# The first layer of a factorisation network in six full tiles and a stacked remainder of 18 products

**Trace summary.** The page is one execution under the profiler, slowest core; times in us unless marked ns, Lnnn a source line. Parts: engine busy times, 40 slices in busy tenths (PEclk is TensorE's granted clock), DMA queues, the critical chain, the costliest instruction groups (busy, mean ns, idle before and its releaser), DMA issues.

```text
span 1377.5 us, 22775 instructions
## 1 busy us (share of the span) xinstructions
PE 1299.1 (94%) x6256; PEld 1070.9 (78%) x6256; DVE 1147.7 (83%) x2999; ACT 847.8 (62%) x2833; POOL 1026.8 (75%) x850
## 2 busy tenths in 40 slices
PE   0689999999999999999999999999999999999998
PEld 0577777887788777887778878887788877788887
DVE  2269999689986999779996899969997799968984
ACT  1156676566656666566665667656665667656772
POOL 7778888678876788677886788867886778845661
PEclk9899999999999999999999999999999999999999
DMA  6121221112111221113210221111211122101000
GB/s 228 35 64 48 46 73 46 30 31 63 47 47 45 37 63 40 32 45 67 52 47 19 41 64 47 48 44 30 61 40 42 45 57 61 42 13 38 6 2 0
DMA packets 100328, 64.91 MB, mean 47 GB/s; under 512 B 70821, under 2 KB 77069, under 8 KB 99525
## 3 DMA queue, kind: packets, MB, share of 16 engines
q1 hardware_dynamic: 89513, 60.70, 16.6%
q0 software_dynamic: 10688, 2.76, 2.5%
HBM read 14.02 MB, written 2.24 MB: 12 GB/s over the span
## 4 chain that ended last, share of the span: by engine, by line
PE 70%; DVE 14%; POOL 9%; issue 4%; ACT 1%; DMA 0%; POOLq 0%; DVEq 0%; ACTq 0%
PE y_act L744 23%; PE y_dve L744 22%; PE cin L735 12%; DVE parts L612 7%; PE misc L778 5%; POOL parts L381 5%; PE g_ps L768 3%; DVE z L576 3%; POOL emb_first L368 3%; DVE z L574 2%; POOL emb L368 2%; PE misc L789 1%; ACT scaled L445 1%; PE misc L799 1%; DVE z_top L640 1%
## 5 line engine op out<-in xcount | busy, mean ns | idle before, releaser
L445 ACT ACTIVATE scaled<-y_act,x_bd 128x128 f32<-128x128 f32 x2560 | 723.7, 373 | 434.9 <-PE y_act L744 421.6
L612 DVE SCALAR_TENSOR_TENSOR parts<-y_dve,x_bd,parts 128x128 f32<-128x128 f32 x2432 | 663.9, 338 | 152.2 <-PE y_dve L744 138.8
L381 POOL TENSOR_TENSOR parts<-parts,scaled 128x512 f32<-128x512 f32 x384 | 533.6, 1390 | 128.6 <-ACT scaled L445 111.3
L368 POOL DMA_INDIRECT emb<-in_tbl,ids_tile x295 | 290.5, 985 | 51.8 <-POOL parts L381 26.4
L744 PE MATMUL y_act<-w_hi,x_hi 128*128 128x512 f32 x640 | 321.1, 502 | 1.8 <-DVE x_lo L595 1.2
L744 PE MATMUL y_dve<-w_hi,x_hi 128*128 128x512 f32 (+1 forms) x640 | 287.3, 449 | 25.2 <-DVE parts L612 24.1
L735 PE MATMUL cin<-z,w 117*128 117x256 f32 (+1 forms) x896 | 267.5, 381 | 0.0
L381 POOL TENSOR_TENSOR parts<-scaled 128x512 f32<-128x512 f32 x128 | 165.1, 1290 | 129.9 <-ACT scaled L445 52.5
L744 PE MATMUL y_act<-w_hi,x_lo 128*128 128x512 f32 x640 | 252.2, 394 | 0.0
L744 PE MATMUL y_act<-w_lo,x_hi 128*128 128x512 f32 x640 | 250.5, 391 | 0.0
L744 PE MATMUL y_dve<-w_hi,x_lo 128*128 128x512 f32 (+1 forms) x640 | 244.5, 382 | 0.0
(11 more groups left out here) (91 smaller groups left out, 756.9 us busy)
## 6 DMA issues: line engine op xcount, KB each, us to landing
x_lay<-x_f SPq DMA_DIRECT2D x558, 78.0 KB
emb<-in_tbl,ids_tile POOLq DMA_INDIRECT x295
x_diag<-x_bd SPq DMA_DIRECT2D x256, 9.8 KB
g_sb<-in_w_t SPq DMA_DIRECT2D x1, 2496.0 KB, 13.0
w<-in_w_t SPq DMA_DIRECT2D x1, 2496.0 KB, 18.8
turned<-emb SPq DMA_DIRECT2D x7, 312.0 KB, 5.2
x_f<-turned SPq DMA_DIRECT2D x7, 312.0 KB
x_f<-turned SPq DMA_DIRECT2D x7, 128.0 KB
```

The source lines that it names most:

```text
L368: nc.gpsimd.indirect_dma_start(out=to[:, f * D:(f + 1) * D], out_offset=None, in_=tables[f], in_offset=bass.IndirectOffsetOnAxis(ap=indice ...
L381: nc.gpsimd.tensor_tensor(out_, a, b, ALU.add).then_inc(s_pool, 1)
L445: ins = nc.scalar.activation(to[:, k * H:(k + 1) * H], y_act[(AC * i + m) % ACT_BANKS][:, k * H:(k + 1) * H], ACT.Copy, scale=x_bd[:, i, j ...
L612: nc.vector.scalar_tensor_tensor(out=acc, in0=bank[:, k * H:(k + 1) * H], scalar=x_bd[:, i, j:j + 1], in1=acc, op0=ALU.mult, op1=ALU.add). ...
```

**Starting point.**

- time, median of 3: 1381.44 us
- profiled execution: time, span: 1379.27 us, 1377.5 us
- granted TensorE clock, mean: 0.994
- TensorE (PE) busy: 1299.1 us (94%)
- VectorE (DVE) busy: 1147.7 us (83%)
- GpSimd (POOL) busy: 1026.8 us (75%)
- ScalarE (ACT) busy: 847.8 us (62%)
- chain that ended last, by engine: PE 70%, DVE 14%, POOL 9%, issue 4%, ACT 1%
- TensorE waits for VectorE's `multiply_add`: 24.1 us in 35 waits
- TensorE waits for `x1_low`: 1.2 us in 1 wait
- layer 0 `cin<-z,w`: 896 records, mean 381 ns, two for each matmul

**Reference program.**

```python
def _cin_layer(X0, Xi, W, b):
    H = W.shape[0]
    Wr = W.reshape(H, F0_, Fi)
    return jnp.einsum('hjk,bjd,bkd->bhd', Wr, X0, Xi) + b[None, :, None]
X0 = embedded_features            # (1024, 39, 16)
Xi = X0
for W, b in Ws:                   # three layers, each 128 outputs
    Xi = _cin_layer(X0, Xi, W, b)
    res.append(Xi.sum(axis=2))
...
h = jnp.maximum(h @ W_top1 + b_top1, 0.0)
h = jnp.maximum(h @ W_top2 + b_top2, 0.0)
y = h @ W_top3
```

**Patch.** Layer 0 is cut into six tiles of 128 rows, made of 3 rotations of 39 and 11 rows with step 2, and a rest of 18 products. The rest is multiplied once for a pair by VectorE, copied twice by ScalarE into a float32r operand (`z_high`), its low part is made by VectorE (`z_low`), and high and low parts, 82 rows stacked, are one float32r matmul of 256 columns. `L0_PLACES` becomes three tiles in the first group of a pair and four in the second, where it was five and two; `x1_high` moves behind the third scaled chunk and `x1_low` behind the third `multiply_add`.

```diff
-SHIFTS = (F + 1) // 2
...
-KT = -(-SHIFTS // SPK)
...
+NA, NB = 2, 3
+KT = NA * NB
+LEFT, RIGHT = [1, 0], [[1, 7, 13], [3, 9, 15], [5, 11, 17]]
+EXTRA = [1, 0, 19, 21, 20]
+ROTATIONS = [[a] * SPK for a in LEFT] + RIGHT
+REST = 18
+REST_LEFT, REST_RIGHT = 4, 22
+LAYS = NA + NB + 2
+RUNS = [[(k * F, r, F, 1) for k, r in enumerate(rotations)] + [(KR, EXTRA[n], P - KR, 2)]
+        for n, rotations in enumerate(ROTATIONS)]
+RUNS += [[(0, REST_LEFT, REST, 2)], [(0, REST_RIGHT, REST, 2)]]
+WRAP = REST_RIGHT + 2 * REST - 1
+HI, HI_AGAIN, LO = 0, 32, 64
+REST_ROWS = LO + REST
...
-L0_PLACES = [(0, 4), (0, 5), (0, 6), (0, 8), (0, 9), (1, 0), (1, 1)]
+L0_PLACES = [(0, 4), (0, 6), (0, 8), (1, 0), (1, 1), (1, 2), (1, 3)]
...
+        x_lay = sb("x_lay", [P, 2, LAYS, QC])
+        z = sb("z", [P, 2, KT + 1, PAIR * P])
+        z_rest = sb("z_rest", [REST_ROWS, PAIR * P], F32R)
...
-                for n, rotations in enumerate(ROTATIONS):
-                    for k, r in enumerate(rotations):
-                        sp.dma_start(x_lay[k * F:(k + 1) * F, q % 2, n, :], cols[r:r + F, :]).then_inc(s_lay[q % 2], 16)
+                for n, runs in enumerate(RUNS):
+                    for run in runs:
+                        sp.dma_start(x_lay[run[0]:run[0] + run[2], q % 2, n, :],
+                                     cols[rows_of(run), :]).then_inc(s_lay[q % 2], 16)
...
+            def z_high(t, pair):
+
+                wait(act, s_z, t, GPT, PAIR * pair + PAIR)
+                wait(act, s_cin0, t, PPT, pair)
+                rest = z[0:REST, pair % 2, KT, :]
+                nc.scalar.copy(z_rest[HI:HI + REST, :], rest)
+                nc.scalar.copy(z_rest[HI_AGAIN:HI_AGAIN + REST, :], rest).then_inc(s_zhi, 1)
+
...
-                        if m == 1 and i % PAIR == PAIR - 1 and not (last and i + 1 >= GPT):
+                        if m == 2 and i % PAIR == PAIR - 1 and not (last and i + 1 >= GPT):
                             x1_high(t, (i + 1) // PAIR)
+                        if m == 2 and i % PAIR == 0 and not (last and i + PAIR >= GPT):
+                            z_high(t, i // PAIR + 1)
...
-                lay = x_lay[0:KR, q % 2, :, cols]
-                to = z[0:KR, i // PAIR % 2, :, i % PAIR * P:(i % PAIR + 1) * P]
-                nc.vector.tensor_tensor(to[:, 0:NB, :], lay[:, 0, :].unsqueeze(1).broadcast_to([KR, NB, P]),
+                lay = x_lay[:, q % 2, :, cols]
+                to = z[:, i // PAIR % 2, :, i % PAIR * P:(i % PAIR + 1) * P]
+                if i % PAIR == PAIR - 1:
+                    both = slice((i % QG - 1) * P, (i % QG + 1) * P)
+                    nc.vector.tensor_tensor(z[0:REST, i // PAIR % 2, KT, :], x_lay[0:REST, q % 2, NA + NB, both],
+                                            x_lay[0:REST, q % 2, NA + NB + 1, both], ALU.mult)
+                nc.vector.tensor_tensor(to[:, 0:NB, :], lay[:, 0, :].unsqueeze(1).broadcast_to([P, NB, P]),
                                         lay[:, NA:NA + NB, :], ALU.mult)
-                nc.vector.tensor_tensor(to[:, NB:KT, :], lay[:, 1, :].unsqueeze(1).broadcast_to([KR, KT - NB, P]),
-                                        lay[:, NA:NA + KT - NB, :], ALU.mult).then_inc(s_z, 1)
+                nc.vector.tensor_tensor(to[:, NB:KT, :], lay[:, 1, :].unsqueeze(1).broadcast_to([P, NB, P]),
+                                        lay[:, NA:NA + NB, :], ALU.mult).then_inc(s_z, 1)
+
+            def z_low(t, pair):
+
+                wait(dve, s_zhi, t, PPT, pair + 1)
+                nc.vector.tensor_tensor(z_rest[LO:LO + REST, :], z[0:REST, pair % 2, KT, :],
+                                        z_rest[HI:HI + REST, :].bitcast(F32), ALU.subtract).then_inc(s_zlo, 1)
...
                         multiply_add(*before, 1)
+                        multiply_add(*before, 2)
                     if i % PAIR == PAIR - 1 and not (last and i + 1 >= GPT):
                         x1_low(t, (i + 1) // PAIR)
-                    if before:
-                        multiply_add(*before, 2)
+                    if i % PAIR == 0 and not (last and i + PAIR >= GPT):
+                        z_low(t, i // PAIR + 1)
                     if i == GPT - 1:
...
-                rows = KLAST if k == SHORT else KR
-                ins = nc.tensor.matmul(cin0, w0[0:rows, k, :], z[0:rows, pair % 2, k, :],
-                                       start=(k == 0), stop=(k == KT - 1))
-                if k == KT - 1:
-                    ins.then_inc(s_cin0, 1)
+                if k < KT:
+                    nc.tensor.matmul(cin0, w0[:, k, :], z[:, pair % 2, k, :], start=(k == 0), stop=False)
+                else:
+                    wait(pe, s_zlo, t, PPT, pair + 1)
+                    nc.tensor.matmul(cin0, w0_rest[:, :], z_rest[:, :], start=False, stop=True).then_inc(s_cin0, 1)
```

More of the change, by code:

```diff
@@ L47 @@
 QC = QG * P
-LAYOUTS = (NA + NB) * SPK
+LAYOUTS = sum(len(runs) for runs in RUNS)
 NDENSE, N1, N2 = 16, 512, 256
@@ L103, in dve_j, with rows_of, dlrm_cin_kernel @@
     return range(JC * (AC + m), min(JC * (AC + m) + JC, F))
+def rows_of(run):
+    at, r, n, step = run
+    return slice(r, r + (n - 1) * step + 1, step)
 def dve_steps(n):
     return n // DC * STEPS + n % DC * JC
-def dlrm_cin_kernel(nc, tables, ids, dense_t, w0a, w0b, b0, w1_t, b1, w2_t, b2,
+def dlrm_cin_kernel(nc, tables, ids, dense_t, w0a, w0b, rest_a, rest_b, b0, w1_t, b1, w2_t, b2,
                     wt1, bt1, wt2, bt2, wt3, identity, spreads, row_mask, turned, out):
@@ L127, in dlrm_cin_kernel @@
         w2 = sb("w2", [P, F, H])
-        w0 = sb("w0", [KR, KT, H])
+        w0 = sb("w0", [P, KT, H])
+        w0_rest = sb("w0_rest", [REST_ROWS, H], F32R)
         wt1_z = sb("wt1_z", [P, 3, N1])
@@ L146, in dlrm_cin_kernel @@
         x_bd = sb("x_bd", [P, GPT, F])
-        x_lay = sb("x_lay", [P, 2, NA + NB, QC])
-        z = sb("z", [P, 2, KT, PAIR * P])
+        x_lay = sb("x_lay", [P, 2, LAYS, QC])
+        z = sb("z", [P, 2, KT + 1, PAIR * P])
+        z_rest = sb("z_rest", [REST_ROWS, PAIR * P], F32R)
         x1_hi = sb("x1_hi", [P, 4 * P], F32R)
@@ L153, in dlrm_cin_kernel @@
         scaled = sb("scaled", [P, SLOTS, JC * H])
-        w0_two = scaled[0:KR, :, :].rearrange("p s n -> p (s n)")[:, 0:2 * KT * H].rearrange(
+        w0_two = scaled[:, :, :].rearrange("p s n -> p (s n)")[:, 0:2 * KT * H].rearrange(
             "p (a k h) -> p a k h", a=2, k=KT)
         spread = scaled[0:WRAP, :, :].rearrange("f s n -> f (s n)")[
-            :, 2 * KT * H:2 * KT * H + (NA + NB) * KR].rearrange("f (n r) -> f n r", n=NA + NB)
+            :, 2 * KT * H:2 * KT * H + LAYS * P].rearrange("f (n r) -> f n r", n=LAYS)
         parts = sb("parts", [P, PARTS, H])
@@ L166, in dlrm_cin_kernel @@
         z_top = sb("z_top", [P, 3, P])
+        rest_two = z_top[0:REST_ROWS, 0:2, :]
+        rest_sum = z_top[0:REST_ROWS, 2, :]
         h1 = sb("h1", [P, N1 // P, P])
@@ L185, in dlrm_cin_kernel @@
         two_banks = [y_dve[2], y_dve[0]]
-        first_banks = [y_dve[2], y_dve[0], y_dve[1], misc, g_ps, y_act[0]]
+        first_banks = [y_dve[2], y_dve[0], y_dve[1], y_act[1], misc, g_ps, y_act[0]]
         s_ids = sem("ids_loaded")
@@ L203, in dlrm_cin_kernel @@
         s_w0sum = sem("w0_summed")
+        s_rest = sem("w0_rest_steps")
         s_bias = sem("biases_made")
@@ L215, in dlrm_cin_kernel @@
         s_lay = [sem("x_laid_out_even"), sem("x_laid_out_odd")]
+        s_zero = sem("z_rest_cleared")
+        s_zhi = sem("z_rest_high_made")
+        s_zlo = sem("z_rest_low_made")
         s_cin0 = sem("cin0_summed")
@@ L244, in dlrm_cin_kernel, with first_parts @@
         block = ctx.enter_context(nc.Block())
+        def first_parts(m):
+            if m == 3:
+                return [(LAYS - 1, 0), (LAYS - 1, 1)]
+            return [(m % 4 * 2 + k, m // 4) for k in range(2)]
         def first_copy(copy, m, written):
[L248 to L251, removed]
+            if m == 3:
+                copy(x_lay[:, 0, LAYS - 1, :], first_banks[m][:, :]).then_inc(written, 1)
+            else:
+                lay, half = first_parts(m)[0]
+                cols = slice(half * PAIR * P, (half + 1) * PAIR * P)
+                bank = first_banks[m][:, :].rearrange("r (k n) -> r k n", k=2)
+                copy(x_lay[:, 0, lay:lay + 2, cols], bank).then_inc(written, 1)
         def slabs(i):
@@ L277, in _ @@
             sp.dma_start(w0_two[:, 1], w0b).then_inc(s_w0, 16)
+            sp.dma_start(rest_two[:, 0], rest_a).then_inc(s_w0, 16)
+            sp.dma_start(rest_two[:, 1], rest_b).then_inc(s_w0, 16)
             sp.dma_start(w1_raw, w1_t).then_inc(s_w1, 16)
@@ L525, in _ @@
             for i in range(0, ZLEAD, PAIR):
-                for m in (0, 2) if i == 0 else (4,):
+                for m in (0, 2) if i == 0 else (4, 6):
                     act.wait_ge(s_spread, m + 1)
                     first_copy(nc.scalar.copy, m, s_first_act)
+                if i == 0:
+                    act.wait_ge(s_zero, 1)
```

(75 more changed lines are left out.)

**Outcome.** Change in run time: +0.18%.

The changed kernel took 1383.39 us (median of 12, 1382.69 to 1384.90) against 1381.39 us for the kernel before in the same runs (median of 12): a ratio of 1.0018, 95% interval 1.001 to 1.0027. It is slower by about 2 us, where 1394 was forecast. The profiled execution has a span of 1381.1 us, against 1377.5; the one of the kernel before was shorter than any of its twelve runs (1379.27 us), so these 3.6 us overstate the change.

What follows compares the result with a forecast made beforehand. TensorE and VectorE were both taken as nearly full, except VectorE around the third layer and top network. Tiles 2 to 3 us longer, less 0.6, gave +14 us over eight, with about 1 at the start: 1394 us, between 1373 and 1410.

Steps and rivals of the forecast that it cites:

- The step that failed: In VectorE's stretch of each tile, the evener placing takes up part of the idle time; no size of its own given.
- The remainder's own price: Over the loop and start: eight tiles give +14 us, with about 1 us at the start for the extra bank.
- TensorE saves about 18 us: Layer 0 on TensorE: float32r remainder replaces a 0.44 us float32 tile, saving about 0.28 us a pair over 64 pairs.
- VectorE gains 1.2 us a pair: VectorE in each pair: two new operations added, products 0.27 us shorter, so about 1.2 us more work.
- The new operations: On VectorE, the remainder's product and `z_low`, 256 elements a pair: 0.6 to 0.9 us each.
- five pairs of each tile are VectorE's, 2 to 3 us a tile longer: Outside the open stretches VectorE gains 6 us against under 4 us of room in 100, lengthening each tile 2 to 3 us.
- the open stretch gives back 0.6 us: Where the third layer and top network are placed, VectorE has room; about 0.6 us a tile is given back.
- the added bank costs about 1 us at the start: Before the loop, the extra bank adds about 1 us.
- `x1_low` one step later leaves TensorE less margin: Before the next group, the later `x1_low` leaves TensorE less margin; no size given.
- The way to the other side: VectorE's 18.5 us idle waits a tile absorb new operations at 0.4 us; TensorE saves 18 less 6: 1370 us. No chance given.

**Why the prediction was right in direction and wrong in size.**

**The main cause.** The change is two parts of opposite sign that nearly cancel, and it took 1383.4 us for 1381.4. The evener placement alone (the layer 0 matmuls three and four to the groups of a pair, `x1_high` and `x1_low` one step later), made in the kernel before, gave 1371.6 us, 10 us less. The stacked remainder on top of it takes 12 us back, although it relieves TensorE of 20. In groups 0 to 7 of a tile TensorE is the limit and its saving shows: 86.64 us for 87.98 with the placement alone. In groups 8 to 15 both engines are nearly full, and the work that the remainder adds to VectorE makes that stretch VectorE's: 75.02 us, 74.13 of them busy, for 72.62 with the placement alone. With one of the two added VectorE operations left out (`z_low`, the remainder's low part) the kernel took 1363.7 us, 20 us less; with TensorE's saving given back, by issuing the cheap matmul four times, it took only about 6 us more.

**The step that failed: the placement stood in the sum at nothing.** The forecast said that VectorE gains 6 us in five pairs of a tile where it has under 4 us of room, so that the stretch gets 2 to 3 us longer "even after the evener placing has taken up part of the idle time". But 6 less 4 is already the 2: no term was taken off for the placement. Measured alone it is worth 10 us, nearly all of the 11 us between 1394 and 1383.4. Which of its three moves gives it was not run apart in that kernel. The remainder's own price was forecast well, about 15 us with the start against 12 measured on top of the placement. That is partly luck: each of the fourth to the seventh tile took 1.1 us more than with the placement alone, where the forecast's terms give 1.9, and a start 2.3 us later in the traces made up for part of it. The sum was also not exact: eight times 2.5 less 0.6, and 1 at the start, give 16 us and not 13. The direction, slower, was right by a balance of 12 against 10.

**That TensorE saves about 18 us and that this does not decide** was right: the stacked matmul costs 0.13 us for 0.44, 20 us in all, and giving them back moved the time by about 6.

**That VectorE gains 1.2 us a pair** was too much. The new operations cost what was said (0.70 and 0.63 us, forecast 0.6 to 0.9 each). But the products of the six tiles became 41.7 us shorter, 0.65 us a pair, where 0.27 were counted for 128 elements less. The 0.27 is right for operations that nothing holds up: their shortest took 0.68 us with 512 elements and 0.54 with 384. The rest is waiting behind GpSimd, of which there was less: of the 128 second products 46 took over 1.6 us, where 58 had. VectorE's busy time grew by 0.62 us a pair against the kernel before, and by 0.77 against the placement alone (1138.1 us busy).

**That five pairs of each tile are VectorE's, 2 to 3 us a tile longer, and the open stretch gives back 0.6 us** put the border in the wrong place. Against the placement alone the four pairs of groups 0 to 7 took 1.34 us less and the other four 2.40 us more. So the gain was twice the forecast one, and the loss was the forecast size. That the room in groups 2 to 5 carries VectorE through group 7 is the likely reason; no run shows it. Against the kernel before, where the placement counts too, it was 1.40 us less and 1.33 more in the fifth tile.

**That the added bank costs about 1 us at the start** is open. The loop began 2.5 us later in the trace, but with the bank alone added the kernel took 1381.26 us against 1381.05, and kernels with the same start-up work began up to 1.6 us apart.

**That `x1_low` one step later leaves TensorE less margin** was right: TensorE's waits for it rose from 1.2 to 10.5 us. With it put back the kernel took 1380.9 us, about 3 us less; the waiting for it only moved to `multiply_add`, 22.9 to 34.6 us.

**The way to the other side**, 1370 us, had the engines' idle waits absorb the new work because the load is even. The 1370 us are about what the placement gives without the remainder; with it, the waits did not absorb it.

**What to carry to other kernels.**

When two engines are each nearly full, price a trade between them stretch by stretch: cut the loop where the limit changes, compare each stretch's length with each engine's busy time in it, and a saving counts only where its engine is the one that fills the stretch. Time a change's parts alone before judging the whole: here a placement of the matmuls worth 10 us was hidden behind a rewrite that cost 12. A part that is named in a forecast needs a number in its sum. An operation's mean duration is no price when part of it is waiting for another engine; look at its shortest and longest instances first.

**What the runs showed of the hardware.**

The second of VectorE's two products of a group has two durations at one shape, by how it meets one of GpSimd's adds. The shortest, median and longest in ns, kernel after:

```profile
L624 DVE TENSOR_TENSOR z<-x_lay x128: 537/543/1646, 65.9 to 1319.2; 128x384 f32<-128x384 f32 x128
```

Of its 128 records 82 lie under 0.6 us and 46 above 1.6, with none between. Each of the 46 began while an add of GpSimd ran and ended 0.41 to 0.42 us after the end of that add. Timeline of the kernel after, first with GpSimd's add begun and VectorE's product behind it, then, in another place, with the product unhindered and GpSimd's add long:

```profile
719.07 1.42 POOL L412 TENSOR_TENSOR parts<-parts,scaled 128x512 f32<-128x512 f32 x1
719.26 1.64 DVE L624 TENSOR_TENSOR z<-x_lay 128x384 f32<-128x384 f32 x1
```

```profile
709.23 2.22 POOL L412 TENSOR_TENSOR parts<-parts,scaled 128x512 f32<-128x512 f32 x1
709.29 0.54 DVE L622 TENSOR_TENSOR z<-x_lay 128x384 f32<-128x384 f32 x1
```

The long one ends 0.41 us after GpSimd's add ended (720.90 against 720.49), somewhat less than the 0.54 us it needs by itself. In the second place the add records 2.22 us, where its group's mean is 1.43: there it looks as if GpSimd was the one to wait. The 42 short products that also began while an add ran all met long adds as well, 1.9 to 2.2 us. The Trainium skill, "SBUF — State Buffer", section "Who interferes with whom", has a VectorE instruction with two inputs in SBUF contend with a GpSimd instruction that reads SBUF, the loser being blocked until the other is done. By that rule, the trace agrees for this product: 1.64 us against 0.54. Which of the two loses, the second place does not settle: there the add's record begins first (709.23 against 709.29), and yet it is the add that is long. The added operations are of that kind, and with only 18 rows and 256 columns they still took 0.41 us at least and up to 1.97 (the remainder's product) and 1.76 (`z_low`). Not expected was that two more such operations shorten their neighbours: in the kernel before with only them added, the products of 512 and 384 elements fell from 1140 and 1041 ns in the mean to 1081 and 944, and the second products of over 1.6 us from 58 to 47, so that 76.7 us of new operations raised VectorE's busy time by 43.7 us. The shortest product stayed as it was (0.54 us). So a mean went down because fewer of them met an add, and not because the work got cheaper. That the added operations take such waits over is inferred from these numbers; no run took GpSimd's adds away.
